# An expert stage's residual base on VectorE, its statistics three images ahead, and the last image by halves of tokens

### Which function is being tuned?

```python
h = tokens(x)                                       # 16 images, S = 256 rows of E = 256
h = h + attention(layernorm(h))                     # 16 heads, causal
y = layernorm(h)                                    # the change acts from here on
sel = argmax(softmax(gelu(y[:, -1] @ Wp1 + bp1) @ Wp2 + bp2))   # one of 8 experts for each image
g = gelu(einsum('bsh,bhf->bsf', y, W1[sel]) + b1[sel])          # 256 -> 512
r = einsum('bsf,bfh->bsh', g, W2[sel]) + b2[sel]                # 512 -> 256
out = h + (y + 0.3 * (r @ Wo + bo))
```

### What does the change do?

VectorE, not ScalarE, makes the residual's base (`ffn_base`), between the parts of r and gL. The statistics (`ffn_in`) and `deviation` of an image are done three images ahead, not two, and GpSimd's `deviation` stands behind `split_2`. ScalarE does `ffn_xn` ahead of both halves of the gelu, not between them. The last image's parts of r, output product, sum and store are done by halves of 128 rows, the second half in the other bank of PSUM.

```diff
@@ -533,9 +533,9 @@
 
             def ffn(n, b, m):
 
-                if not isinstance(n, int) or n + 2 < B:
-                    deviation(n + 2, b)
                 split_2(n + 1, 1 - b)
+                if not isinstance(n, int) or n + 3 < B:
+                    deviation(n + 3, 1 - b)
                 if not isinstance(n, int) or n + 2 < B:
                     split_1(n + 2, b)
 
@@ -557,11 +557,12 @@
             normalise(UNITS + 1, B, UNITS + 1)
             split_2(1, 1)
             split_1(2, 0)
+            deviation(3, 1)
             ffn(1, 1, 0)
             router(1, 1)
             for n in range(2, 4):
                 ffn(n, n % 2, 1)
-            images(pool, ffn, B - 1, done=4)
+            images(pool, ffn, B - 1, done=4, ahead=3)
 
         @block.sync
         def _(sp):
@@ -704,9 +705,12 @@
             for n in (B - 3, B - 2):
                 ffn(n, n % 2, n // 2)
             store(B - 2, 0)
-            store(B - 1, 1)
+            for tt in range(TT):
+                need_sp(f_fin, (B - 1) * TT + tt + 1)
+                sp.dma_start(out[B - 1:B, tt * P:(tt + 1) * P].rearrange("o p e -> p (o e)"),
+                             fin[1][:, tt * E:(tt + 1) * E]).then_inc(f_out[1], 16)
             for b in range(2):
-                sp.wait_ge(f_out[b], 16 * (B // 2))
+                sp.wait_ge(f_out[b], 16 * (B // 2 + b))
 
         @block.scalar
         def _(act):
@@ -855,13 +859,11 @@
 
                 ffn_xh(n + 1, 1 - b)
                 split_2(n + 1, 1 - b, m + b)
-                ffn_gelu(n + 1, 1 - b, (0,))
                 if not isinstance(n, int) or n + 2 < B:
                     ffn_xn(n + 2, b)
-                ffn_gelu(n + 1, 1 - b, (1,))
+                ffn_gelu(n + 1, 1 - b)
                 if not isinstance(n, int) or n + 2 < B:
                     split_1(n + 2, b, m + 1)
-                    ffn_base(n + 2, b)
                     biases(n + 2, b, m + 1)
 
             def middle(u):
@@ -905,14 +907,11 @@
             ffn_xh(2, 0)
             ffn_gelu(1, 1, (1,))
             split_1(2, 0, 1)
-            ffn_base(2, 0)
             biases(2, 0, 1)
             split_2(2, 0, 1)
-            ffn_gelu(2, 0, (0,))
             ffn_xn(3, 1)
-            ffn_gelu(2, 0, (1,))
+            ffn_gelu(2, 0)
             split_1(3, 1, 1)
-            ffn_base(3, 1)
             biases(3, 1, 1)
             for n in range(2, 4):
                 ffn(n, n % 2, n // 2)
@@ -1200,14 +1199,48 @@
                     dve.scalar_tensor_tensor(out=f, in0=y_ps(b)[:, tt * E:(tt + 1) * E], scalar=0.3, in1=h_row(n, tt),
                                              op0=ALU.mult, op1=ALU.add).then_inc(f_fin, 1)
 
+            def ffn_base(n, b):
+
+                need(dve, f_xn, (n + 1) * TT)
+                for tt in range(TT):
+                    dve.tensor_scalar(h_row(n, tt), h_row(n, tt), fone[b][:, tt:tt + 1], fneg[b][:, tt:tt + 1],
+                                      ALU.mult, ALU.add).then_inc(f_base, 1)
+
             def ffn(n, b, m, step=None):
-                if not isinstance(n, int) or n + 2 < B:
-                    ffn_in(n + 2, b)
                 ffn_xt(n + 1, 1 - b)
                 ffn_rl(n, b)
                 router(1, step)
+                if not isinstance(n, int) or n + 2 < B:
+                    ffn_base(n + 2, b)
+                if not isinstance(n, int) or n + 3 < B:
+                    ffn_in(n + 3, 1 - b)
                 ffn_gl(n + 1, 1 - b)
                 ffn_fin(n, b, m)
+
+            def last_image(n, b, m):
+
+                for tt in range(TT):
+                    if tt == 0:
+                        need(dve, f_d, n + 1)
+                        need(dve, f_wb, n + 1)
+                        need(dve, f_y, n - 1)
+                    for c in range(CH):
+                        t0 = c * S + tt * P
+                        dve.tensor_scalar(rH[b][:, t0:t0 + P], PO[:, t0:t0 + P],
+                                          WB[b][:, FT + c:FT + c + 1], None, ALU.add)
+                    dve.drain()
+                    for c in range(CH):
+                        t0 = c * S + tt * P
+                        dve.scalar_tensor_tensor(out=rL[b][:, t0:t0 + P], in0=PO[:, t0:t0 + P],
+                                                 scalar=WB[b][:, FT + c:FT + c + 1], in1=rH[b][:, t0:t0 + P],
+                                                 op0=ALU.add, op1=ALU.subtract).then_inc(f_r, 1)
+                need(dve, f_out[b], m * 16)
+                for tt in range(TT):
+                    need(dve, f_y, n + 1 + tt)
+                    need(dve, f_base, (n + 1) * TT)
+                    dve.scalar_tensor_tensor(out=fin[b][:, tt * E:(tt + 1) * E],
+                                             in0=y_ps(b ^ tt)[:, tt * E:(tt + 1) * E], scalar=0.3, in1=h_row(n, tt),
+                                             op0=ALU.mult, op1=ALU.add).then_inc(f_fin, 1)
 
             def after(u):
 
@@ -1251,18 +1284,21 @@
             inverse(UNITS + 1, B, UNITS + 1)
             ffn_xt(2, 0)
             ffn_rl(0, 0)
+            need(dve, f_base, 2 * TT)
+            ffn_base(2, 0)
             ffn_gl(1, 1)
             join(B - 1)
             ffn_fin(0, 0, 0)
             ffn_rl(1, 1)
+            ffn_base(3, 1)
+            ffn_in(4, 0)
             ffn_gl(2, 0)
             ffn_fin(1, 1, 0)
             router(1, 1)
             for n, step in ((2, 7), (3, 2), (4, 4), (5, 8)):
                 ffn(n, n % 2, n // 2, step)
-            images(dve, ffn, B - 1, done=6)
-            ffn_rl(B - 1, 1)
-            ffn_fin(B - 1, 1, B // 2 - 1)
+            images(dve, ffn, B - 1, done=6, ahead=3)
+            last_image(B - 1, 1, B // 2 - 1)
 
         @block.tensor
         def _(pe):
@@ -1565,6 +1601,19 @@
                                     start=False, stop=(c == CH - 1))
                 ins.then_inc(f_y, 1)
 
+            def last_image(n, b):
+                for tt in range(TT):
+                    need(pe, f_r, n * CH + (tt + 1) * CH)
+                    need(pe, f_fin, (n - 1 + tt) * TT)
+                    bank = y_ps(b ^ tt)[:, tt * E:(tt + 1) * E]
+                    mm(bank, ones_k[0:96, :], bo_k[0:96, :], start=True, stop=False)
+                    for c in range(CH):
+                        t0 = c * S + tt * P
+                        ins = three(bank, (rH[b], rL[b]), (woH, woL),
+                                    lambda r_: r_[:, t0:t0 + P], lambda w: w[:, c * E:(c + 1) * E],
+                                    start=False, stop=(c == CH - 1))
+                    ins.then_inc(f_y, 1)
+
             def ffn(n, b, m, steps=()):
                 ffn_tr(n + 1, 1 - b)
                 ffn_down(n, b)
@@ -1612,7 +1661,7 @@
             ffn(5, 1, 2)
             images(pe, ffn, B - 1, done=6)
             ffn_down(B - 1, 1)
-            ffn_y(B - 1, 1)
+            last_image(B - 1, 1)
 
 
 # ---- launch: one core; numpy only lays the arrays out ----
```

More of the change, by code:

```diff
@@ L341, in last_slot, with images @@
             body(u, u // 2, u, 0)
-        def images(eng, body, count, done=0):
-            turns = (B - 2) // 2
+        def images(eng, body, count, done=0, ahead=2):
+            turns = (B - ahead) // 2
             for n in range(done, 2):
```

### What did one profiled run look like?

One profiled execution on the slowest core, in us unless ns is written; L12 is line 12 of the kernel. 1 busy time (PEld: TensorE's weight loads), 2 busy tenths in 40 slices (PEclk: granted clock), 3 DMA queues, 4 the chain that ended last, 5 costly groups with the idle time before them and its releaser, 6 DMA issues.

```text
span 559.1 us, 13238 instructions
## 1 busy us (share of the span) xinstructions
PE 500.4 (89%) x4494; PEld 416.4 (74%) x4494; DVE 380.5 (68%) x668; ACT 337.7 (60%) x544; POOL 332.0 (59%) x462
## 2 busy tenths in 40 slices
PE   1993888999999999999999989997899979999996
PEld 1692776877777777877787767775589878888885
DVE  6596454677788768877788767786766746566563
ACT  1200223367677667767785787676496777878781
POOL 8030222267786778776877667773656747575660
PEclk9995989999999999999999999997899999999999
DMA  8500023357748685768586857674134444444421
GB/s 245 196 2 0 1 50 65 57 98 124 126 97 130 108 130 106 119 104 137 110 133 123 134 87 123 107 155 159 59 107 143 149 134 141 137 156 146 136 76 38
DMA packets 75358, 62.16 MB, mean 111 GB/s; under 512 B 7296, under 2 KB 70832, under 8 KB 75312
## 3 DMA queue, kind: packets, MB, share of 16 engines
q1 hardware_dynamic: 74464, 61.37, 50.7%
q10 hardware_dynamic: 848, 0.19, 0.2%
HBM read 23.52 MB, written 4.19 MB: 50 GB/s over the span
## 4 chain that ended last, share of the span: by engine, by line
PE 62%; ACT 15%; DVE 9%; issue 8%; DVEq 2%; SPq 2%; POOL 2%; ACTq 1%; DMA 0%; POOLq 0%
PE PO L1389 8%; PE PM L1470 5%; PE PM L1274 4%; PE S L1366 4%; PE S L1339 4%; PE PM L1276 4%; PE PM L1275 3%; ACT S L848 3%; PE S L1320 3%; PE S L1335 3%; PE PO L1301 3%; PE S L1350 2%; ACT hN L837 2%; PE S L1355 2%; PE S L1274 2%
## 5 line engine op out<-in xcount | busy, mean ns | idle before, releaser
L499 POOL TENSOR_SCALAR_AFFINE_SELECT PT<-PT 128x512 f32<-128x512 f32 x128 | 78.4, 636 | 64.0 <-ACT PT L799 64.0
L799 ACT ACTIVATE PT<-S 128x1536 f32<-128x1536 f32 x64 | 92.7, 1448 | 8.6 <-PE S L1370 7.6
L1123 DVE TENSOR_REDUCE mx<-S 128x4 f32<-128x1024 f32 x64 | 76.7, 1198 | 27.7 <-PE S L1339 27.7
L1389 PE MATMUL PO<-PT,Va 128*32 128x256 f32 (+1 forms) x1024 | 56.2, 338 | 5.3 <-POOL PT L499 5.3
L457 POOL TENSOR_TENSOR QR<-QF,QB 128x512 f32<-128x512 f32 x32 | 37.0, 1156 | 37.9 <-ACT QB L756 37.4
L514 POOL TENSOR_TENSOR wL<-farena,wH 128x1024 fp32r<-128x1024 f32 x15 | 32.9, 2193 | 39.8 <-ACT wH L811 39.7
L1099 DVE RECIPROCAL SC<-SC 128x256 f32<-128x256 f32 x32 | 55.6, 1737 | 0.2
L1177 DVE TENSOR_TENSOR gL<-S,gH 128x512 fp32r<-128x512 f32 x32 | 21.9, 688 | 40.2 <-ACT gH L852 40.2
L1389 PEld LDWEIGHTS PO<-PT,Va 128*32 128x32 f32 x1024 | 27.4, 110 | 27.8 <-issue 8.9
L1126 DVE TENSOR_REDUCE mx<-S 128x4 f32<-128x512 f32 x64 | 43.4, 679 | 5.8 <-PE S L1355 5.7
L777 ACT COPY OS<-PO 128x512 f32<-128x512 f32 x32 | 18.7, 586 | 40.6 <-PE PO L1389 40.4
(11 more groups left out here) (198 smaller groups left out, 1534.5 us busy)
## 6 DMA issues: line engine op xcount, KB each, us to landing
QK<-QB SPq DMA_DIRECT2D x192, 128.0 KB, 3.9
farena<-in_wx SPq DMA_DIRECT2D x16, 515.0 KB, 3.7
farena<-in_wx SPq DMA_DIRECT2D x16, 512.0 KB, 3.7
hN<-in_x SPq DMA_DIRECT2D x8, 512.0 KB, 9.4
AU<-OS SPq DMA_DIRECT2D x32, 128.0 KB, 3.9
SC<-OS SPq DMA_DIRECT2D x32, 128.0 KB, 3.6
out_h<-fin SPq DMA_DIRECT2D x16, 256.0 KB, 2.1
QK<-mB SPq DMA_DIRECT2D x64, 4.0 KB
```

Source lines behind the costliest of these rows:

```text
L499: pool.affine_select(out=v, in_=v, compare_op=ALU.is_ge, fill=0.0, base=0, pattern=[[0, GH], [1, P]], channel_multiplier=-1).then_inc(s_se ...
L799: nc.scalar.activation(PT[:, g, :], S2[:, :], ACT.Exp, scale=float(D) ** -0.5).then_inc(s_exp, 1)
L1123: dve.tensor_reduce(m[:, 1, :], S1[:, 0:1024].rearrange("p (h q) -> p h q", h=GH), AX, ALU.max).then_inc(s_mx, 1)
L1389: ins = mm(dst, vb[:, kt, h, :, :].rearrange("p d c -> p (d c)"), pr, start=(kt == 0), stop=(kt == 1), skip_group_check=True)
```

### How long did it take before?

| what | value |
|---|---|
| time, median of 3 runs | 566.07 us (561.7, 566.07, 566.3) |
| the profiled execution: its time, its span | 561.24 us, 559.1 us |
| busy share: TensorE, VectorE, ScalarE, GpSimd | 89%, 68%, 60%, 59% |
| 479 to 491 us, of 12.00 us: TensorE, VectorE, ScalarE, GpSimd busy | 10.95, 8.08, 10.04, 8.66 us |
| the chain that ended last, whole span: TensorE, ScalarE, VectorE | 62%, 15%, 9% |
| the same from 430 us on: ScalarE's gelu (L848), base (L837), W1 copy (L811), xn (L831) | 12.0%, 9.6%, 6.8%, 6.5% |
| granted TensorE clock from 407 us on, mean DMA share 479 to 491 us | 1.00, 0.41 |

### Did it help?

Run time went down by 2.6%.

The changed kernel takes 550.28 us (median of 4 runs, 549.25 to 553.41); the kernel before took 566.18 us over 4 runs (561.7 to 566.84). The ratio of the two sets of runs is 0.9741, with a 95% interval of 0.9687 to 0.9796: faster by 2.0 to 3.1% (the quotient of the two medians alone would be 0.972). The profiled execution took 550.26 us, its span is 548.5 us.

A forecast was written before the change was run, and what follows sets the result against it. The prediction took a loop of waits in the expert stage, closed by GpSimd's branch near TensorE's floor, as the bound. 9.1 us from 13 turns and 0.5 us from the last image, off 566.07, gave 556.5 us, range 549 to 562 us.

The forecast's parts named there:

- The loop, and its two branches: Expert stage: one image, 8.81 us, is a loop of waits; after W1's copy, ScalarE's and GpSimd's branches end nearly together.
- ScalarE's branch: Expert stage, ffn_base, xh and xTL after W1's copy: gives up 2.1 us, from xn and ffn_base.
- TensorE's floor: Expert stage: weight loads idled 0.93 us an image, so TensorE needs about 7.9 us an image.
- GpSimd's branch: Expert stage, wL ahead of the next ffn_up: gives up only xn's 1.0 us, closing at 7.9 to 8.3 us an image.
- The term: Expert stage, turns of images 2 to 14: 0.7 us saved in each of 13 turns, 9.1 us.
- The last image: End of the expert stage, done by halves: more small VectorE instructions but an earlier first store, 0.5 us allowed.
- VectorE's part: Expert stage, VectorE idle between the rL parts and gL: takes about the same work as ffn_base's 1.09 us.
- The sum: Whole kernel: turns and last image together take 9.6 us off 566.07, giving 556.5 us.
- The way to the other side: Expert stage: late xn delays ffn_base and gL, TensorE idles 0.9 us more a turn, 578 us; slower: chance 0.05.

### Why the prediction came true, and where its sum was off

The main cause: xn, ScalarE's normalised rows of an image, was taken out from between the two halves of the gelu, where its 1.1 us held back the second half, W1's copy on ScalarE, GpSimd's subtraction of W1's low part (wL) and with it the next image's first product (ffn_up). With this order, and all else as changed but the residual's base left on ScalarE, an image took 8.01 us against 8.89 before (means of the last nine turns), and the kernel 0.9753 times the time of before; the whole change has 8.05 us and 0.9741. What makes the order possible is the statistics' lead: with the statistics and the factors that GpSimd makes of them (`deviation`) put back to two images ahead and to the head of the turn, and all else as changed, an image took 9.04 us, since ScalarE waited 2.68 us in one image and 3.02 us in the next for these factors, and the kernel took 1.0016 times the time of before.

Point by point:

- **The loop, and its two branches.** The prediction said that the turn is a loop of waits with two branches behind the gelu, that ScalarE's branch would lose 2.1 us and GpSimd's only 1.0, and that the second would decide, at 7.9 to 8.3 us an image. The traces show 7.91 and 8.26 us in turn, the longer one where the subtraction takes 2.41 us and ends 0.10 us ahead of ffn_up. That step held, and so did TensorE's floor of about 7.9 us, read from the idle time of its weight loads: in the shorter turn it does not wait.
- **The base is not worth its 1.1 us.** The prediction did not count it, and rightly: with the base on VectorE, xn back between the halves and all else as changed, an image took 8.75 us, 0.14 less than before. In that kernel each of the nine ffn_up starts 0.10 or 0.11 us behind the end of GpSimd's subtraction, so GpSimd's branch set the turn and what ScalarE no longer did shortened almost nothing. Before, ScalarE waited 1.66 and 1.78 us in turn ahead of the gelu, which was room enough for xn with the base left where it was (0.65 and 0.81 us of wait then remain); with the base gone too it sits idle for 1.52 and 2.02 us there. With the cost named below, the expert stage takes 137.13 us with the base on VectorE and 135.36 us with it on ScalarE: that half of the change is a loss.
- **The size of the turn's gain.** The term was 0.7 us for each of 13 turns, 9.1 us; measured it is 11.75 us. The last nine turns gave 0.83 us each, 7.49 us: of the 0.13 us a turn that were missing, 0.08 come from the turn it started from, since 8.81 us is one image, the shorter of two that alternate, while the mean of nine is 8.89; the rest is the end, 8.05 instead of 8.1 us. The larger error is in the four turns ahead of them, for which the sum took the same 0.7 us without rows of their own: they gave 4.26 us where 2.8 were counted. In one of them TensorE waits for the router's gelu on ScalarE; that wait fell from 2.68 to 0.77 us, and that turn alone gave 1.94 us.
- **The last image.** 0.5 us was allowed for doing it by halves of 128 rows; the end is 1.01 us shorter, 13.94 us, and with the last image done whole it is 14.85 us again against 14.95 before. So the halves give 0.91 us.
- **A cost that the sum did not have.** The first base on VectorE cost 1.66 us: its pair of instructions took 2.81 us because it met GpSimd's subtraction, and it stood ahead of gL, for which TensorE waited. With that pair alone put behind gL it took 0.73 us, and the stretch up to ffn_up of image 2 took 14.56 us, against 16.18 with the change and 14.52 before. The prediction had counted VectorE's part as free, since VectorE was idle there.
- **The sum.** 11.75 + 1.01 - 1.66 = 11.1 us in the traces, against 9.6 us predicted. That the two lie so close is in part luck: the turns and the end gave 3.16 us more than was counted, and the cost that was left out took 1.66 us of it back. The medians say 15.9 us; the 4.8 us beyond the traces come from the profiled execution of before, which was 4.9 us quicker than the median of its runs, and no trace shows where its slower runs lost that time. So 550.28 us lies 6.2 us below the forecast mostly for a reason that the prediction did not treat.
- **The way to the other side.** The fear was that xn comes late, that VectorE's base and gL wait for it, and that a turn grows by 0.9 us. With the lead of three images xn is not late: once it is done, ScalarE still waits 1.5 us or more for ffn_up. With a lead of two it was late, and the turn grew by 0.15 us beyond that of before.

### What carries over to other kernels?

Where an engine has a wait in a loop, ask first whether work that stands between two steps of the loop can be moved into that wait; here this gave the whole gain of the repeating turns, and moving other work to another engine gave 0.14 us of a turn at most, because a second branch of the loop was as long. Such a move needs its inputs earlier, so look for what makes them and give it a lead of one more turn. Before work goes to an idle engine, ask too what runs on the other engines at that moment: here the base cost more on VectorE than it gave. And take the length of a turn as a mean over an even count of turns, when buffers alternate (over the first eight of the nine turns the means are 8.91 and 8.07 us).

### What did the runs show of the hardware that had not been expected?

VectorE's base, a tensor_scalar that reads and writes SBUF, waits while GpSimd runs a tensor_tensor that began before it. All 28 of them in the changed kernel (duration in ns: least, median, longest):

```profile
L1206 DVE TENSOR_SCALAR hN<-hN,farena x28: 397/408/2491, 421.0 to 529.0; 128x256 f32<-128x256 f32 x16, - x12
```

The longest began 0.04 us after a 2.38 us subtraction on GpSimd and lasted 0.1 us or so longer than it; gL, whose first input is in PSUM, ran beside the same subtraction without loss when it stood there instead (1.28 us for two halves). The 28 instructions are 14 pairs. The seven pairs that began during one of GpSimd's subtractions took 1.05 to 2.81 us, and each ended 0.47 or 0.48 us behind it; the other seven took 0.72 to 0.74 us. In the repeating turns the base met GpSimd's other subtraction in every second image, mostly at 1.18 us a pair, at no cost that the turns show (8.05 us against 8.01 with the base on ScalarE). GpSimd's own time did not change (2.01 and 2.41 us). The kernel before had shown the same already, in its router: an 8x256 tensor_scalar on VectorE that took 2.13 us beside a subtraction of 2.01 us, and 0.40 us the other time it ran:

```profile
436.23 2.01 POOL L519 TENSOR_TENSOR wL<-farena,wH 128x1024 fp32r<-128x1024 f32 x1
...
436.25 2.13 DVE L1146 TENSOR_SCALAR farena<-farena 8x256 f32<-8x256 f32 x1
```

The Trainium skill, page "SBUF — State Buffer", section "Who interferes with whom", states that VectorE's tensor_scalar can enter a mode that takes the port pair it shares with GpSimd, and that "Whoever issues first gets the shared pair for the whole instruction"; an instruction of VectorE with at most one input in SBUF, outside those modes, does not contend. By that rule a base that runs in such a mode, which no row names, ends just behind the subtraction, and gL runs freely; the traces agree on both, with 2491 ns against a median of 408 ns, and 1.28 us for two gL halves.

GpSimd's subtraction of the same 128x1024 elements takes 2.01 us for one of the two buffers and 2.41 us for the other, in every run; no run here shows why.
